# Two sums for the expert outputs, low-rank weights in a ring place, and an up loop that starts with the first token block

## The diff under test

- A second sum in DRAM is zeroed, in the block of the gated feed-forward; blocks of even number add into the one and of odd number into the other, and an add waits for the last but one.
- In the same early block, eight of the low-rank weights are copied into one DRAM tensor. When the last expert that uses ring place 2 is done, they are loaded from there into that place.
- In the low-rank block the rows of both sums are read back and VectorE adds them. `wo` and `eoa` are loaded at the block's start.
- The up loop begins once the first token block is summed, split and projected; the pieces of token blocks 1 to 3 are set between the steps of the first one. The order of folds, bias adds and splits is changed to fit; the split halves of `wi`, `wo` and half of `x` lie in the other two ring places.

```diff
 def add_rows(pool, scr, ids, y, x_y, x_z, b):
     pool.wait_ge(x_y, b + 1)
-    wait(pool, x_z, 16 * b)
-    pool.indirect_dma_start(scr[3], ..., y[b % YB][:, :], None,
-                            bounds_check=N + P - 1, compute_op=ALU.add).then_inc(x_z, 16)
+    wait(pool, x_z[b % 2], 16 * (b // 2))
+    pool.indirect_dma_start(scr[3 + b % 2], ..., y[b % YB][:, :], None,
+                            bounds_check=N + P - 1, compute_op=ALU.add).then_inc(x_z[b % 2], 16)
...
# gated_ffn, sync, at its end
+                sp.dma_start(scr[4].rearrange("(t p) d -> p t d", p=P),
+                             bcast(xT[:, 0, N:N + D], 1, PAIRS + 1)).then_inc(b_far, 16)
+                copy_kept(sp, io, scr, b_far)
+                sp.wait_ge(b_far, 16 * (1 + len(KEPT)))
...
# experts, sync, at its end
+                done = sp.value_load(end[0:1, EM - RING:EM - RING + 1], min_val=1, max_val=NBK)
+                sp.wait_ge(x_down, done)
+                load_kept(sp, scr, kept, l_in)
...
# experts, scalar
-                    wait(act, x_z, 16 * (b - YB + 1))
+                    wait(act, x_z[b % 2], 16 * ((b - YB) // 2 + 1))
...
# lora_ffn, sync
-                for dst, name in ((cia, "l_cia"), (cib, "l_cibT"), (coa, "l_coa"), (cob, "l_cobT")):
-                    sp.dma_start(dst[:, :], io[name]).then_inc(l_small, 16)
-                sp.dma_start(wi[:, :, :], ...).then_inc(l_wi, 16)
-                sp.dma_start(eia[:, :, :], ...).then_inc(l_e[0], 16)
-                sp.dma_start(eib[:, :], io["l_eibT"]).then_inc(l_e[1], 16)
-                sp.wait_ge(x_z, 16 * NBK)
+                sp.dma_start(wo[:, :, :], ...).then_inc(l_wo, 16)
+                sp.dma_start(eoa[:, :, :], ...).then_inc(l_eoa, 16)
+                for k in range(2):
+                    sp.wait_ge(x_z[k], 16 * ((NBK + 1 - k) // 2))
                 for t in range(NTB):
                     sp.dma_start(acc[:, 4 * t:4 * t + 4, :], scr[3]...).then_inc(z_in[t], 16)
+                    for o in range(KT):
+                        sp.dma_start(rows_odd(t, o), scr[4]...).then_inc(z_in[t], 16)
-                sp.dma_start(wo[:, :, :], ...).then_inc(l_wo, 16)
-                sp.dma_start(eoa[:, :, :], ...).then_inc(l_e[2], 16)
-                sp.dma_start(eob[:, :], io["l_eobT"]).then_inc(l_e[3], 16)
...
# lora_ffn, tensor: the order ahead of the up loop
+                pe.wait_ge(l_in, 16 * len(KEPT))
+                folded(range(FW))
+                for n in range(4):
+                    down_bias(n)
+                folded(range(FW, FW + FO))
+                for n in range(4, XN):
+                    down_bias(n)
+                sums_transposed(0)
+                sums_transposed(1)
+                low_of(0)
                 pe.wait_ge(l_wl, UP)
...
# and inside the loop, first token block
                             if f:
                                 second(u, par, f - 1)
+                            if first(u) and f in (2, 4):
+                                sums_transposed(1 + f // 2)
+                            if first(u) and f in (2, 4, 6):
+                                low_of(f // 2)
...
# lora_ffn, vector, first token block of the loop
+                            if first(u) and f in (0, 2, 4):
+                                for o in range(KT):
+                                    x_summed(KT + f + o)
+                            if first(u) and f in (1, 3, 5):
+                                for o in range(KT):
+                                    x_lo(KT + f - 1 + o)
+                                if f < 5:
+                                    for o in range(KT):
+                                        rows_summed(f // 2 + 2, o)
+                            if first(u) and f in (3, 5, 7):
+                                low_masked(f // 2)
+                                low_lo(f // 2)
```

More of the change, by code:

```diff
@@ L129, in build_program @@
         scr = [nc.dram_tensor("m_split", (EM, P, 2, MW), F32).ap(), nc.dram_tensor("m_bias_rows", (EM, 2 * IM), F32).ap(),
-               nc.dram_tensor("m_rows", (N + P, D + EM), F32).ap(), nc.dram_tensor("m_sums", (N + P, D), F32).ap()]
+               nc.dram_tensor("m_rows", (N + P, D + EM), F32).ap(), nc.dram_tensor("m_sums_even", (N + P, D), F32).ap(),
+               nc.dram_tensor("m_sums_odd", (N + P, D), F32).ap(),
+               nc.dram_tensor("l_kept", (P, 2 * MW), F32).ap()]
         c0 = ctx.enter_context(ExitStack())
@@ L145, in build_program @@
                 g_in = sem("g_in", kept=True)
-                gated_ffn(nc, io, banks, sb, sem, xT, eo, sT, slot_sample, block_expert, b_ws, b_w, g_w, g_in)
+                gated_ffn(nc, io, banks, sb, sem, xT, eo, sT, slot_sample, block_expert, b_ws, b_w, g_w, g_in, scr)
                 clear()
@@ L149, in build_program @@
                 cbT = sb("m_weightsT", [P, TB])
+                ring = sb("ring", [P, RING, 2, MW], F32R)
                 lg = sb("lg", [P, PAIRS, EM], F32, c)
@@ L171, in build_program @@
             y = [sb(f"x_y{k}", [P, D], F32, c0, "right") for k in range(YB)]
-            x_y, x_z = sem("x_out_weighed"), sem("x_out_added")
+            x_y, x_z = sem("x_out_weighed"), [sem(f"x_out_added_{n}") for n in ("even", "odd")]
             acc = zT[:, :, :].rearrange("p k n -> p (k n)").rearrange("p (t d) -> p t d", d=D)
+            l_in = sem("l_kept_weights_in")
+            kept = kept_places(ring[:, RING - 1, :, :].rearrange("p a w -> p (a w)").bitcast(F32))
             routing = route(nc, io, banks, sb, sem, lg, ident, cols, scr, tables, consts, cbT, rowb, b_in, ring, m_ring, sem("m_weights_out"), g_out, xg, x_rows)
-            experts(nc, io, banks, sb, sem, xT, ident, cols, scr, ring, rowb, b_in, m_ring, tables, consts, x_y, x_z, y, xg, x_rows, routing)
+            experts(nc, io, banks, sb, sem, xT, ident, cols, scr, ring, rowb, b_in, m_ring, tables, consts, x_y, x_z, y, xg, x_rows, routing, kept, l_in)
         c1 = ctx.enter_context(ExitStack())
         n_w, n_in = attention1_tensors(sb, sem, c1)
-        lora_ffn(nc, io, banks, sb, sem, xT, zT, acc, ident, oh_lora, n_w, n_in, scr, ids, y, x_y, x_z, db, cbT)
+        lora_ffn(nc, io, banks, sb, sem, xT, zT, acc, ident, oh_lora, n_w, n_in, scr, ids, y, x_y, x_z, db, cbT, ring, kept, l_in)
         f_w, f_in = adapter_tensors(sb, sem, ctx)
@@ L744, in mm3, with gated_ffn @@
     return pe.matmul(out, w[1], x[0], start=False, stop=stop)
-def gated_ffn(nc, io, banks, sb0, sem, xT, eo, sT, slot_sample, block_expert, ws, b_w, g_w, g_in):
+def gated_ffn(nc, io, banks, sb0, sem, xT, eo, sT, slot_sample, block_expert, ws, b_w, g_w, g_in, scr):
     with ExitStack() as c:
@@ L779, in gated_ffn @@
         HI_AT = (0, 1, 3, 4, 6, 7)
+        b_far = sem("b_sums_cleared_and_weights_copied")
         ORDER = ((0, 0), (0, 1), (1, 0), (1, 1))
@@ L1326, in add_rows @@
     pool.wait_ge(x_y, b + 1)
[L1327 to L1329 removed]
+    wait(pool, x_z[b % 2], 16 * (b // 2))
+    pool.indirect_dma_start(scr[3 + b % 2], bass.IndirectOffsetOnAxis(ap=ids[:, b:b + 1], axis=0), y[b % YB][:, :], None,
+                            bounds_check=N + P - 1, compute_op=ALU.add).then_inc(x_z[b % 2], 16)
 def places(nc, table, b, engine, low, high):
@@ L1338, in places, with experts @@
     return {b + k: v for k, v in enumerate(values)}
-def experts(nc, io, banks, sb0, sem, xT, ident, cols, scr, ring, rowb, b_in, m_ring, tables, consts, x_y, x_z, y, xg, x_rows, routing):
+def experts(nc, io, banks, sb0, sem, xT, ident, cols, scr, ring, rowb, b_in, m_ring, tables, consts, x_y, x_z, y, xg, x_rows, routing, kept, l_in):
     ids, after, slot_of, end, hot, cum, past, num_of, ps = tables
@@ L1581, in load_attention1, with kept_places, copy_kept, load_kept @@
         sp.dma_start(w[n][:, :, :], io[name].rearrange("(k p) n -> p k n", p=P)).then_inc(n_in, 16)
-def lora_ffn(nc, io, banks, sb0, sem, xT, zT, acc, ident, oh_lora, n_w, n_in, scr, ids, y, x_y, x_z, db, cbT):
+KEPT = (("l_wiT", P, KT, FF), ("l_eiaT", P, KT, P), ("l_eibT", P, 1, FF), ("l_eobT", P, 1, D),
+        ("l_cia", RL, 1, D), ("l_cibT", RL, 1, FF), ("l_coa", RL, 1, FF), ("l_cobT", RL, 1, D))
+def kept_places(flat):
+    at, out = 0, []
+    for _, rows, k, n in KEPT:
+        out.append(flat[0:rows, at:at + k * n].rearrange("p (k n) -> p k n", k=k) if k > 1 else flat[0:rows, at:at + n])
+        at += k * n
+    assert at <= 2 * MW and (EM - RING) % RING == RING - 1
+    return out
+def copy_kept(sp, io, scr, done):
+    for (name, rows, k, _), at in zip(KEPT, kept_places(scr[5])):
+        sp.dma_start(at, io[name].rearrange("(k p) n -> p k n", p=rows) if k > 1 else io[name]).then_inc(done, 16)
+def load_kept(sp, scr, kept, l_in):
+    for t, at in zip(kept, kept_places(scr[5])):
+        sp.dma_start(t, at).then_inc(l_in, 16)
+def lora_ffn(nc, io, banks, sb0, sem, xT, zT, acc, ident, oh_lora, n_w, n_in, scr, ids, y, x_y, x_z, db, cbT, ring, kept, l_in):
     with ExitStack() as c:
@@ L1589, in sb @@
```

(144 more changed lines are left out.)

1 line of the change is left out of this document (removed).

## What the kernel has to compute

```python
# first layer, mixture of experts: 8 experts, 4 of them for each token
gate_up = einsum('nd,ejd->nej', x, gate_up_proj) + gate_up_proj_bias
gate, up = split(gate_up, 2, axis=-1)
act = (clip(up, -7, 7) + 1) * min(gate, 7) * sigmoid(1.702 * min(gate, 7))
out = einsum('nei,edi->ned', act, down_proj) + down_proj_bias
y = einsum('ned,ne->nd', out, combine)              # weighed sum over the experts; x + y follows
...
# second layer, feed-forward with common and per-sample low-rank terms (ALPHA = 2)
hidden = x @ wi.T + ALPHA * (x @ common_wi_a.T) @ common_wi_b.T + expert_lora(x, ids, experts_wi_a, experts_wi_b)
hidden = relu(hidden)
out = hidden @ wo.T + ALPHA * (hidden @ common_wo_a.T) @ common_wo_b.T + expert_lora(hidden, ids, experts_wo_a, experts_wo_b)
```

## Where the time went without the edit

| what | value |
|---|---|
| runs | 1616.88, 1614.28, 1616.66 us; median 1616.66 |
| profiled execution | time 1612.02 us, span 1610.2 us |
| TensorE busy (matmul) | 1463.3 us, 91% of the span |
| VectorE busy | 915.8 us, 57% |
| ScalarE busy | 673.1 us, 42% |
| GpSimd busy | 637.0 us, 40% |
| mean granted TensorE clock | 0.946 of full speed |

### One profiled run, no edit

The page is one execution under the profiler, slowest core; times in us unless marked ns, Lnnn a source line. Parts: engine busy times, 40 slices in busy tenths (PEclk is TensorE's granted clock), DMA queues, the critical chain, the costliest instruction groups (busy, mean ns, idle before and its releaser), DMA issues. The chain is left out here.

```text
span 1610.2 us, 30596 instructions
## 1 busy us (share of the span) xinstructions
PE 1463.3 (91%) x10597; PEld 1306.3 (81%) x10597; DVE 915.8 (57%) x1788; ACT 673.1 (42%) x1393; POOL 637.0 (40%) x483
## 2 busy tenths in 40 slices
PE   5899999999699999999649999899996899899987
PEld 4799989998698989999638888788884688777776
DVE  5544445442788887444576776567764322367635
ACT  4355555563666665333223343334332211233354
POOL 3444455444777773100224444445543200122223
PEclk9899999998899999999569999999996999999978
DMA  6233444337344442000354444453336000021001
GB/s 223 72 116 111 136 145 144 106 125 281 131 159 168 170 171 81 2 1 2 133 213 121 126 126 126 125 129 58 55 44 181 5 1 1 18 72 30 2 8 47
DMA packets 99955, 159.54 MB, mean 99 GB/s; under 512 B 20745, under 2 KB 70482, under 8 KB 98782
## 3 DMA queue, kind: packets, MB, share of 16 engines
q1 hardware_dynamic: 86174, 138.67, 24.9%
q0 software_dynamic: 13632, 18.91, 7.1%
HBM read 116.42 MB, written 41.13 MB: 98 GB/s over the span
## 5 line engine op out<-in xcount | busy, mean ns | idle before, releaser
L1328 POOL DMA_INDIRECT m_sums<-x_y,m_ids x71 | 115.4, 1626 | 181.9 <-DMA m_sums<-x_y,m_ids 101.6
L931 DVE TENSOR_TENSOR hl<-hf,hh 128x256 fp32r<-128x256 f32 x152 | 127.0, 835 | 0.2
L742 PE MATMUL bank<-ring,x_hi 128*128 x284 | 119.1, 419 | 6.8 <-DVE x_lo L1516 6.8
L965 DVE TENSOR_TENSOR hf<-bank,ge 128x256 f32<-128x256 f32 x152 | 64.0, 421 | 104.5 <-ACT ge L907 102.9
L907 ACT ACTIVATE ge<-bank 128x256 f32<-128x256 f32 x152 | 58.2, 383 | 152.0 <-PE bank L744 151.9
L397 POOL TENSOR_TENSOR e_lo<-e_raw,e_hi 128x512 fp32r<-128x512 f32 x48 | 60.5, 1286 | 145.4 <-ACT e_hi L617 145.4
L743 PE MATMUL bank<-ring,x_hi 128*128 x284 | 112.5, 396 | 0.0
L744 PE MATMUL bank<-ring,x_lo 128*128 x284 | 112.4, 396 | 0.0
L375 POOL TENSOR_TENSOR qk<-rc,rs 128x512 f32<-128x512 f32 x64 | 81.1, 1278 | 68.2 <-DVE rs L682 67.0
L742 PE MATMUL bank<-xgh,w0h 128*128 128x256 f32 x304 | 87.9, 289 | 19.6 <-DVE xgl L978 12.2
L1465 ACT ACTIVATE x_hi<-bank 128x256 fp32r<-128x256 f32 x71 | 27.2, 384 | 187.5 <-PE bank L1409 179.2
(11 more groups left out here) (390 smaller groups left out, 4514.6 us busy)
## 6 DMA issues: line engine op xcount, KB each, us to landing
ring<-m_split SPq DMA_DIRECT2D x8, 3072.0 KB, 11.0
m_split<-e_hi SPq DMA_DIRECT2D x48, 256.0 KB, 3.4
m_split<-e_lo SPq DMA_DIRECT2D x48, 256.0 KB, 3.7
w0s<-in_c_Wi SPq DMA_DIRECT2D x11, 1024.0 KB, 7.4
w1s<-in_c_Wi SPq DMA_DIRECT2D x11, 1024.0 KB, 6.8
w2s<-in_c_Wo SPq DMA_DIRECT2D x11, 1024.0 KB, 5.6
wsub<-in_c_wT SPq DMA_DIRECT2D x32, 256.0 KB, 3.1
e_raw<-in_m_guT SPq DMA_DIRECT2D x32, 256.0 KB, 4.3
```

What stands on the lines that cost most here:

```text
L742: pe.matmul(out, w[0], x[0], start=start, stop=False)
L931: dve.tensor_tensor(hl[m % LAG][:, :], hf[m % 2][:, :], hh[m % LAG][:, :].bitcast(F32), ALU.subtract).then_inc(b_hl, 1)
L965: dve.tensor_tensor(hf[f % 2][:, :], banks[2 + f % 2][:, 0:SW], ge[f % 2][:, :], ALU.mult).then_inc(b_hf, 1)
L1328: pool.indirect_dma_start(scr[3], bass.IndirectOffsetOnAxis(ap=ids[:, b:b + 1], axis=0), y[b % YB][:, :], None, bounds_check=N + P - 1, co ...
```

## On the chip

Run time went down by 1.3%.

| | before | after |
|---|---|---|
| median of the runs | 1615.52 us (4 runs, 1614.28 to 1616.88) | 1594.89 us (4 runs, 1591.0 to 1596.97) |
| ratio, 95% interval | | 0.9874, 0.9855 to 0.9893 |
| profiled execution, span | 1612.02 us, 1610.2 us | 1593.95 us, 1591.9 us |
| TensorE busy | 1463.3 us | 1466.7 us |
| VectorE busy | 915.8 us | 921.2 us |

The change took 20.6 us off.

What follows compares the result with a forecast made beforehand. The prediction took TensorE to bound the expert blocks and the low-rank feed-forward, standing still at the seam between them. Gains of 6, 9 and 6 us sum to 21 us: 1616.7 becomes 1595 us, range 1582 to 1607.

Steps and rivals of the forecast that it cites:

- The seam: End of the expert blocks: with two sums GpSimd finishes before TensorE, so the next block starts near 1213 us; 6 us gained.
- the 5 us between GpSimd's last add and the next block: End of the expert blocks: the next block begins 5 us after GpSimd's last add is issued, assumed to stay.
- The way into the feed-forward: Low-rank block's start to the first token block's second product: 41.9 us becomes an estimated 33 us; 9 us gained.
- about 7 us of TensorE work: Low-rank block: TensorE work estimated to move behind the up loop's start, named as counting against the gain there.
- The stalls in the expert blocks: Inside the expert blocks: TensorE stalls of 9.2 us in three times follow late adds; earlier adds gain 6 us.
- The side effects counted as nothing: Earlier block: zeroing the second sum and copying the weights run there; counted as nothing.
- The counter-case of 1625 us: Slower case: sum loads contend with last adds, inserted pieces delay hidden steps, the seam's wait isn't the adds; slower: 0.05.
- the pieces set into the first token block: Up loop, part of the slower case: these pieces hold up each hidden step by 2 to 3 us.

## Looking back

### Why the prediction was right in its time and wrong in its parts

The main cause of the 20.6 us is the second sum. An indirect add no longer waits for the one before it but for the last but one, and with this alone the kernel took 1600.09 us in place of 1615.92, 15.8 us less. Everything else of the change without it took 1617.32 us, some 1.4 us more than before (0.5 to 4.2 us by the interval). On top of the two sums the rest is worth 5.2 us, because starting the up loop early pays then: with the loop begun late again the changed kernel took 1601.09 us in place of 1594.89. The forecast of 1595 us came from three terms, 6 + 9 + 6 us (1616.7 less their sum is 1595.7), and each of them was off.

- **The seam, 6 us forecast, 10.7 measured.** That GpSimd's chain of adds held the next block back was right. The step that failed was to keep the 5 us between GpSimd's last add and the next block and to count them from TensorE's end. The next block starts 5.0 us after that add is issued in the kernel before and 5.1 us after it now, but these 5 us run from GpSimd's end, not from TensorE's: its add now ends at 1196.0 us, 4.3 us ahead of TensorE's end, so that they pass beneath the last matmuls. What GpSimd does in them no run shows. TensorE's gap shrank from 11.48 to 0.82 us.
- **The way into the feed-forward, 9 us forecast, minus 2.1 measured.** The way to the second product was estimated at 33 us and measured at 35.0, so that was nearly right; the gain of 9 us was not. The step that failed was to count the gain there: the forecast saw about 7 us of TensorE work move behind the loop's start and did not take them off again. They come back in the loop: from the second product to the end of the last hidden piece the loop took 128.8 us and now takes 137.8. Two prices were wrong besides. The second sum's price in this block, its loads and the adds of its rows, is 7.8 us (177.9 us with the two sums alone, 170.1 before); the forecast named it and gave it no price of its own. And the ring's new address was no term at all: with the ring, the tile that holds these weights, moved by 96 bytes the block takes 167.2 us, 5.0 less than in the changed kernel. So what the change does besides the two sums, the early loop and the early weights above all, won 10.7 us in this block (177.9 to 167.2), of which only 5.6 arrived.
- **The stalls in the expert blocks, 6 us forecast, 7.5 measured net.** The forecast took the 9.2 us of three waits for the work of late adds. For one of the three, 2.5 us in the last block, that was wrong: it is there after the change too. For the others it was right, and they were worth more than their waits, since the granted clock also fell there: over the 69 block periods behind the first, the time above the steady period fell from about 11 us to nothing. But each steady block grew by 0.05 us, 3.5 us in 70, again by the ring's address: with the ring moved the period fell from 4.99 to 4.94 us.
- **The side effects counted as nothing** were rightly so: zeroing the second sum and copying the weights ran in the earlier block, and the expert blocks start within 0.2 us of where they did (836.63 and 836.78 us by their first `x_lo`; about 855 us is where the first add goes out). In the other kernels this start lay at up to 838.46 us, so a cost of up to some 2 us isn't excluded.

By the profiled executions the forecast sum of 21 us became 18.3: 4.7 us more at the seam, 1.5 us more in the expert blocks, 11.1 us less in the low-rank block, and 2.3 us behind it that the change doesn't touch. The medians lie 2.3 us further apart than these spans, and so the time met the forecast of 1595 us. That it did is luck, by its parts. The counter-case of 1625 us, with the seam's wait due to something else, is refuted by the 0.82 us that the two sums alone leave of it. Nor did the pieces set into the first token block hold TensorE up: it was busy for 42.65 of the 44 us from 1236 to 1280 us, so the longer steps there are its own work.

Of the clock the busy times by stretch show that TensorE stays at its lower level, 1.2 GHz, through half of the way in before the change and through most of it after: from 1222 to 1240 us of the kernel before it was busy for 14.49 of 18 us, and the granted clock was 0.50. After the change the granted clock was 1.00 until 1202 us and 0.50 from 1203 to 1233. It fell after a standstill of only 0.82 us, while TensorE was busy without a gap with matmuls over 16 partitions. The first up products fall into that stretch: their matmuls start 0.43 us apart until about 1233 us and 0.23 us behind it. That is a cost of starting early which the forecast didn't count; no run here measures it by itself.

On the spacing, the Trainium skill, "TensorE: Matmul & The Clock Gate", section "Wait — 56ns, not 53.3ns?", gives 215.7 ns from start to start for back-to-back matmuls of 512 columns at the full clock. No run here shows it: each matmul here comes with a weight load of its own, and in the up loop they start 226.7 ns apart, or 232.0 with the ring at its new address; for this kernel the measurement decides. The Trainium skill, "SBUF — State Buffer", section "Operand start alignment", treats the start address as a question of what is legal and says that its runs timed nothing; here 96 bytes were worth 5.8 us.

### What to carry to other kernels

A chain of dependent DMAs that just fits the step of the pipeline (here an add each 4.6 us in a step of 4.94) costs nothing in the steady part and shows at its ends and wherever another load delays it; two accumulators give it a whole step of slack, and they should be priced with their read-back. When work is moved behind a start, count the stage to its end and not to its first useful instruction. After a tile changes its place, compare the spacing of unchanged matmuls in the two traces: a few nanoseconds each are invisible in a list of waits.

### What the runs showed of the hardware that was not expected

Matmuls whose operands are tiles in SBUF ran 2.3% wider (0.2320 in place of 0.2267 us) when one large tile among them began at 64 modulo 256 bytes, and ran at the old spacing when it began at 160 as the others do. In the up loop this held also for products with no operand in the moved tile, such as `low_lo` with `eib_hi` (0.236 us); those next to them do have one. The granted clock was 1.00 in the steady stretches of both. The mechanism stays open.
